# Gathers of a graph network, let go by the messages two pairs back with one wait for each pair

## What was changed

GpSimd no longer waits before each of the four blocks of a pair for the block of the pair four back. It waits once, before the first block, for all messages of the pair two back (`s.m`), in both stages, and in the first stage also for all sums of the pair four back.

```diff
             def gather_all(n, s):
                 def slot(k, u, end):
+
                     pool.wait_ge(s.rec[u], turns(s, k, u, U, 16, last))
+                    if type(k) is not int or k >= U:
+                        if n == 0:
+                            pool.wait_ge(s.sum, nth(k - U, NB))
+                    if type(k) is not int or k >= 2:
+                        pool.wait_ge(s.m, nth(k - 2, NB))
+                    settle(pool)
                     for b, (t0, t1) in enumerate(BLK):
-                        if type(k) is not int or k >= U:
-                            if n == 0:
-                                pool.wait_ge(s.sum, nth(k - U, b + 1))
-                            else:
-                                pool.wait_ge(s.m, nth(k - U, b + 1))
-                        settle(pool)
                         for t in range(t0, t1):
                             pool.indirect_dma_start(
```

## The program it belongs to

```python
# layer 0: attention over the edges
xl = h @ Wl + bl;  xr = h @ Wr + br;  e = edge_attr @ We
m = leaky_relu(xl[src] + xr[dst] + e, 0.2)
logits = m @ att
ex = exp(logits - segment_max(logits, dst)[dst])
alpha = ex / (segment_sum(ex, dst)[dst] + 1e-16)
out = segment_sum(xl[src] * alpha[:, None], dst) + bias_out
...
# layer 1: messages over the edges
em = concatenate([x[src], x[dst]]) @ msg_w + msg_b
em = relu(layer_norm(em, msg_g, msg_beta)) * edge_weights[:, None]
msgs = segment_sum(em, dst) / counts
```

## Where the time went without the edit

| what | value |
|---|---|
| time, median of 3 runs | 3360.96 us |
| the profiled execution: its own time | 3348.15 us |
| the profiled execution: span | 3346.2 us |
| PE busy | 1850.0 us, 55% |
| PE weight loads busy | 1334.3 us, 40% |
| DVE busy | 1565.6 us, 47% |
| ACT busy | 950.1 us, 28% |
| POOL (GpSimd) busy | 1675.9 us, 50% |
| software DMA queue (the gathers) | 53248 packets, 109.16 MB, 17.2% of 16 engines |
| hardware DMA queue q1 | 152454 packets, 110.34 MB, 11.9% |
| mean granted TensorE clock | 0.733 |

### Profiler output for the unedited kernel

The page is one execution under the profiler, slowest core; times in us unless marked ns, Lnnn a source line. Parts: engine busy times, 40 slices in busy tenths (PEclk is TensorE's granted clock), DMA queues, the critical chain, the costliest instruction groups (busy, mean ns, idle before and its releaser), DMA issues.

```text
span 3346.2 us, 44194 instructions
## 1 busy us (share of the span) xinstructions
PE 1850.0 (55%) x9871; PEld 1334.3 (40%) x9934; DVE 1565.6 (47%) x4902; ACT 950.1 (28%) x3613; POOL 1675.9 (50%) x1711
## 2 busy tenths in 40 slices
PE   3256666777766766665255455554545454455461
PEld 2144444555545544544133333333333333333351
DVE  8234444444444444466244444444444444444478
ACT  1023333333333323332122232223222222222230
POOL 3455666666666656601645544544554454445422
PEclk9678888888888888876566666666666676666676
DMA  6523333333333333323222222222222222222211
GB/s 146 159 61 71 73 72 78 72 73 73 74 72 72 73 70 72 72 57 98 56 54 63 59 56 54 64 58 53 60 62 55 55 64 58 54 55 63 59 52 39
DMA packets 213672, 228.61 MB, mean 68 GB/s; under 512 B 102953, under 2 KB 160204, under 8 KB 213551
## 3 DMA queue, kind: packets, MB, share of 16 engines
q0 software_dynamic: 53248, 109.16, 17.2%
q1 hardware_dynamic: 152454, 110.34, 11.9%
q10 hardware_dynamic: 7914, 8.49, 0.9%
HBM read 194.60 MB, written 33.24 MB: 68 GB/s over the span
## 4 chain that ended last, share of the span: by engine, by line
issue 32%; PE 27%; another core or an unknown queue 20%; DVE 10%; ACT 6%; DMA 2%; SPq 1%; ACTq 1%; POOL 1%; DVEq 0%; POOLq 0%
PE psum L816 5%; PE psum L834 5%; PE psum L821 4%; PE psum L755 4%; ACT room L963 3%; PE psum L722 2%; PE psum L727 2%; PE psum L737 2%; DVE room L1450 2%; ACT room L954 1%; DVE room L1426 1%; PE psum L745 1%; PE psum L685 1%; ACT room L1013 1%
## 5 line engine op out<-in xcount | busy, mean ns | idle before, releaser
L649 POOL DMA_INDIRECT room<-src_table,rec x1664 | 1603.4, 964 | 1535.8 <-DMA rec<-rec_rows 643.7
L1436 DVE TENSOR_TENSOR room<-psum,msg_g 128x384 f32<-128x384 f32 (+1 forms) x256 | 150.6, 588 | 910.5 <-remote 718.4
L1013 ACT ACTIVATE room<-psum 128x128 f32<-128x128 f32 x832 | 219.3, 275 | 1164.0 <-DVE room L1436 696.1
L755 PE MATMUL psum<-room 128*125 128x128 f32 x1664 | 289.9, 321 | 356.0 <-ACT room L963 291.4
L834 PE MATMUL psum<-room 128*125 128x128 f32 x1664 | 343.3, 347 | 244.7 <-issue 223.4
L816 PE MATMUL psum<-room,ident 128*128 128x384 f32 (+1 forms) x512 | 307.5, 682 | 300.1 <-issue 224.8
L1274 DVE TENSOR_TENSOR room<-psum,room 128x384 f32<-128x384 f32 (+1 forms) x256 | 151.2, 591 | 671.1 <-ACT room L945 480.4
L821 PE MATMUL psum<-room 125*128 125x128 bf16 x2496 | 278.6, 255 | 294.9 <-issue 291.3
L834 PEld LDWEIGHTS psum<-room 128*125 128x125 f32 x1664 | 290.3, 249 | 292.7 <-issue 288.0
L755 PEld LDWEIGHTS psum<-room 128*125 128x125 f32 x1664 | 243.6, 221 | 396.9 <-ACT room L963 321.0
L821 PEld LDWEIGHTS psum<-room 125*128 125x128 bf16 x2496 | 212.4, 116 | 469.4 <-issue 451.0
(11 more groups left out here) (176 smaller groups left out, 2141.1 us busy)
## 6 DMA issues: line engine op xcount, KB each, us to landing
room<-dst_perm SPq DMA_DIRECT2D x128, 406.2 KB
room<-src_table,rec POOLq DMA_INDIRECT x1664
room<-dst_table SPq DMA_DIRECT2D x128, 62.5 KB
src_table<-room SPq DMA_DIRECT2D x24, 224.0 KB
dst_table<-room SPq DMA_DIRECT2D x24, 224.0 KB
st_in<-state SPq DMA_DIRECT2D x64, 64.0 KB
state<-st_out SPq DMA_DIRECT2D x64, 64.0 KB
st_in<-state SPq DMA_DIRECT2D x64, 62.5 KB
```

The source lines that it names most:

```text
L649: pool.indirect_dma_start(out=xg[:, u, t * P:(t + 1) * P], out_offset=None, in_=src_table[n][:, :], in_offset=bass.IndirectOffsetOnAxis(ap ...
L755: i = nc.tensor.matmul(sum_bank[u % 2][0:W, 0:D], prob[:, c, t - t0, 0:W], xg[:, u, t * P:(t + 1) * P], start=(t == 0), stop=(t == T - 1), ...
L1013: i = nc.scalar.activation(sq[:, j * P:(j + 1) * P], msg_bank[b][:, j * P:(j + 1) * P], ACT.Square, accum_out=var_e[:, c, j:j + 1])
```

## On the chip

Change in run time: +6.3%.

The kernel took 3574.78 us (median of 4 runs, 3573.24 to 3577.1) against 3358.56 us before (4 runs): a ratio of 1.0635, 95% interval 1.0604 to 1.0665, 216 us slower. The profiled execution has a span of 3575.2 us; that of the kernel before has 3346.2 us.

The account below looks back on a forecast made before the run. It took gathers to slow the other engines while they run, none arriving late. 3361 us plus 90 us (first stage) plus 0 us (second) gave 3451 us, stated as 3450 us, 8 times in 10 between 3250 and 3580 us.

Parts of the forecast that it names:

- the mechanism of the first stage's loss: First stage: thirteen unbroken gathers, about 16 us, starve the other engines until the gathers pause; one resumption per pair is lost.
- the size of the first stage's loss: First stage: 2 us a pair for unbroken gathers, 64 x 2 = about 128 us, discounted to 90 us.
- a third of the gap: First stage: estimated loss of 2 us a pair, from 20.6 us a pair there against 26.8 us in the second stage.
- 0 us for the second stage: Second stage: gathers already run thirteen in a row; the new wait moves the 10.57 us pause without changing a pair's time.
- the strongest way to a faster kernel: Second stage: list already loaded, 3 us of the 10.57 us pause go for each of 64 pairs, about 3170 us; faster 0.32.

## Looking back

### Why the prediction was partly right, and where it failed

The prediction was 3450 us, slower by 90 us; the kernel took 3574.78 us, slower by 216 us. The direction was right, and so was the mechanism of the first stage's loss; two terms of the sum were not.

**What bounds the kernel.** The prediction said that no gather arrives late, and that gathers slow the other engines while they run. That held in the first stage. With the change TensorE waited 2.9 us in all for gathered data there, and around the end of 59 of the stage's 62 runs of gathers ScalarE stood 11.9 to 13.2 us, as a rule until 2.6 to 2.9 us after the last gather of the run had been issued. In the second stage it is less plain: there TensorE was busy for all of 4 us in the middle of such a run.

**The main cause.** In the first stage the change replaces two short runs of gathers for each pair (six and seven, as a rule) by one of thirteen, and sets its start to the end of a pair's messages. The other engines work on for 5 to 7 us and then stand until the run is over; the rest of their work for the pair is left for the pause, which grew to 11.3 us. The stage went from 1341 to 1733 us. With everything of the change kept and one wait added that cuts the run into seven and six, it took 1324 us, so the unbroken run of a whole pair is the cause and not the shorter lead. Which wait cuts it counts little: before the change waits for sums did, in the added wait it is messages. With the run left whole but started by the sums four pairs back alone, it took 1561 us: about 220 us of the 392 come with the whole run alone, and about 172 us more with starting it always right after a pair's messages.

**The first step that failed: the size of the first stage's loss.** The prediction took a third of the gap between the two stages' times for a pair, 2 us for each of 64 pairs, 128 us, and wrote it down to 90 us. It was 392 / 64 = 6.1 us a pair. No row gave a reason for the third, and two things were missed. The whole run alone cost 220 / 64 = 3.4 us a pair, and in the second stage, which already ran whole pairs, a pause put into each pair took the stage from 1472 to 1287 us, 185 / 64 = 2.9 us a pair: the price was about half of the gap. And the place of the run's start, for which the sum had no term, cost 172 / 64 = 2.7 us more. That 6.1 us comes close to the whole gap is chance, since the gap had another part: 2.5 us a pair of the second stage went with the waits for indices (next step). The gap itself was put at 6.2 us, from 26.8 us for a pair in the second stage; the window that it was read from gives 1610 / (789 / 13) = 26.5 us, and a gap of 5.9 us, which changes nothing in the sum.

**The second step that failed: 0 us for the second stage.** The prediction held that the new wait only moves the pause there. The wait shortened the pause: before, GpSimd waited 497.8 us in 54 waits for indices within the stage; after, in none, and the gathers started at once when the messages were done. A pair's pause fell from 9.6 to 7.1 us on average by the gaps between gathers in the trace, and the stage from 1641 to 1478 us. With the wait for the messages of the pair three back in place of two, and the first stage as before, it took 1481 us, so the gain does not hang on a start two pairs back. The prediction named this as the strongest way to a faster kernel, 3 us a pair and about 3170 us; it came true, at 163 / 64 = 2.5 us a pair, and the first stage's loss outweighed it. Both belonged in one sum.

That the total was missed by only 125 us is luck: the two misses, 302 us in the first stage and 163 us in the second, have opposite signs.

**What stays open.** That runs of a pair's gathers hold up the other engines is shown by cutting them; through what they do it is not. Nor does a run here put the cut at other places in the pair: in the second stage, with the added wait there as well, runs of thirteen across the border of two pairs stood in a stage of 1287 us, so the count alone is not the rule. A wait for data or for a buffer does not account for all of it: SyncE, which here only issues transfers, slows as well. Its issues after, in the first stage while no gather runs, and in the second during and just behind the thirteen gathers that run from 2766.90 to 2782.84 us:

```profile
738.34 0.36 SPq L490 DMA_DIRECT2D pair_info<-pair_list  x1
738.90 0.31 SPq L491 DMA_DIRECT2D room<-dst_perm  x1
739.40 0.28 SPq L492 DMA_DIRECT2D room<-dst_table  x1
```

```profile
2779.76 0.73 SPq L490 DMA_DIRECT2D pair_info<-pair_list  x1
2784.09 0.73 SPq L491 DMA_DIRECT2D room<-dst_perm  x1
2785.55 0.00 SPq L492 DMA_DIRECT2D room<-dst_table  x1
```

The kernel has no wait between these three loads. From the first to the last it took 739.40 - 738.34 = 1.06 us in one case and 2785.55 - 2779.76 = 5.79 us in the other. Nor do the engines wait for code that is loaded behind the gathers, as far as the trace shows transfers of code: from 350 to 1770 us, in which 676 gathers run for 52 pairs, the queues for instructions moved one packet.

```profile
q0 software_dynamic: 21632, 44.35, 12.5%
q1 hardware_dynamic: 55640, 33.45, 8.5%
q14 instruction: 1, 0.01, 0.0%
```

The Trainium skill, page "SBUF — State Buffer", section "Who interferes with whom", says of the ports of that memory that TensorE and ScalarE never wait on anyone. By that rule the 13 us that ScalarE stands here are no wait for such a port. No run here tests it.

### What to carry to other kernels

When GpSimd issues many indirect gathers, count how many run without a pause, and look on the timeline whether the other engines stand until the run ends: here a wait that cut each pair's thirteen into seven and six took a stage from 1733 us with the whole runs to 1324 us. The count is not all: the same thirteen cost more when they always started right after a pair's messages (1733 us) than when they did not (1561 us). A wait that looks like a delay can be worth more than an early start, as long as the data still comes in time. Where two stages share one piece of code, sum the change for each stage by itself, since here +392 and -163 us lay under one +229.

### What the runs showed of the hardware

The other engines' progress beside indirect gathers depended on how the same gathers were grouped: the first stage's 64 pairs of thirteen gathers took 1733 us in runs of thirteen and 1324 us in runs of seven and six, with nearly the same work in both (VectorE busy 590 and 593 us). The second stage fell from 1641 us to 1478 us with the indices at hand, and to 1287 us with a pause inside each pair as well, though there runs of thirteen across the border of two pairs remained.

A gather can be held up itself. On the timeline before, one takes 1.66 us instead of 0.94 beside a VectorE operation:

```profile
703.23 1.66 POOL L649 DMA_INDIRECT room<-src_table,rec  x1 [0.30 <-issue]
...
703.70 1.08 DVE L1254 TENSOR_SCALAR room<-room,node_id 125x1664 f32<-125x1664 int16 x1
```

The Trainium skill, page "SBUF — State Buffer", section "Who interferes with whom", describes a lock between GpSimd and some VectorE operations, `tensor_scalar` among them; this row agrees with it. It does not explain the loss: with the change the mean gather was shorter, 950 ns against 964, and the kernel was slower.
